# Three single PSUM banks for the statistics' scores, two for the output's, two for the experts' steps

### What does this kernel compute?

```python
def step(carry, kv):                       # over the 32 key blocks of 64, for 16 heads
    o, m, l = carry
    kj, vj = kv
    s = jnp.einsum('bhnqd,bhkd->bhnqk', qb, kj) * scale
    m_new = jnp.maximum(m, s.max(axis=-1))
    p = jnp.exp(s - m_new[..., None])
    alpha = jnp.exp(m - m_new)
    l_new = alpha * l + p.sum(axis=-1)
    o_new = (alpha[..., None] * o + jnp.einsum('bhnqk,bhkd->bhnqd', p, vj)) / l_new[..., None]
    return ((o_new, m_new, l_new), None)
...
h1 = jax.nn.gelu(jnp.einsum('bth,efh->btef', x, w1) + b1, approximate=False)
expert_outputs = jnp.einsum('btef,ehf->bteh', h1, w2) + b2      # 8 experts, the top 2 of a token are kept
...
xn = _layernorm(x, axis=-1)
x = x + _L1_attn_ref(xn, ...) + _L1_ffn_ref(xn, ...)
```

### Which lines change?

The eight PSUM banks are dealt out anew. Halves of `s` scores (512 columns, one bank) take banks 0, 1, 2 in rotation, and each half waits for the reader of the half three before it. Where both halves of a step lie in adjacent banks (two steps of three) VectorE and ScalarE read them with one instruction as before; for every third step (banks 2 and 0) each reads them with two instructions of 512 columns. `o`, `turn` and `X` share one unit, banks 3 and 4. The output accumulates in bank 5, and `U` and `D` have two slots, banks 6 and 7, where they had three.

```diff
-                    if kind in ("s", "o", "turn", "X"):
-                        n = count["unit"] = count.get("unit", -1) + 1
-                        key = ("unit", n % 2)
+                    if kind in ("o", "turn", "X"):
+                        key = ("unit", 3)
                     elif kind in ("U", "D"):
                         n = count["slot"] = count.get("slot", -1) + 1
-                        key = ("slot", n % 3)
+                        key = ("slot", 6 + n % 2)
...
+                def s_parts(n):
+                    return [(0, 2, 2 * n % 3)] if n % 3 != 1 else [(0, 1, 2), (1, 1, 0)]
+                s_reads = list(itertools.accumulate([0] + [len(s_parts(n)) for n in range(64 * NPAIR)]))
+
+                def s_read(m):
+
+                    n, c = divmod(m, 2)
+                    return s_reads[n] + (1 if len(s_parts(n)) == 1 else c + 1)
...
                             for c in range(2):
                                 k0 = (2 * hh + c) * CW
-                                mm = t.matmul(unit(place[st], c * CW, (c + 1) * CW), QA[par][u % 2][:, qt * 128:(qt + 1) * 128],
+                                m = 2 * nth[st] + c
+                                if m >= 3:
+                                    t.wait_ge(es_done, s_read(m - 3))
+                                mm = t.matmul(bank(m % 3), QA[par][u % 2][:, qt * 128:(qt + 1) * 128],
                                               KA[par][u % 3][:, k0:k0 + CW], start=True, stop=True)
                             mm.then_inc(s_mm, 1)
...
-                            s.activation(es[n % 2][:], unit(place[st]), AF.Exp, bias=rn[:, n % 4:n % 4 + 1]).then_inc(es_done, 1)
+                            for c, w, b in s_parts(n):
+                                s.activation(es[n % 2][:, c * CW:(c + w) * CW], unit(b, 0, w * CW), AF.Exp,
+                                             bias=rn[:, n % 4:n % 4 + 1]).then_inc(es_done, 1)
...
-                            v.tensor_reduce(bass.AP(m, c0, [[NQ, 128], [1, 16], [1, 1]]),
-                                            unit(place[st]).rearrange("p (b k) -> p b k", k=64), axis=AX.X, op=ALU.max)
+                            for c, w, b in s_parts(n):
+                                v.tensor_reduce(bass.AP(m, c0 + 8 * c, [[NQ, 128], [1, 8 * w], [1, 1]]),
+                                                unit(b, 0, w * CW).rearrange("p (b k) -> p b k", k=64), axis=AX.X, op=ALU.max)
```

More of the change, by code:

```diff
@@ L1 @@
+import itertools
 import numpy as np
@@ L1409, in woven_stage @@
                     holder[key] = st
-                vacated = {"s": es_done, "o": p_done, "turn": bt, "X": x_cp, "U": h_ev, "D": y_ev}
+                vacated = {"o": p_done, "turn": bt, "X": x_cp, "U": h_ev, "D": y_ev}
                 WBASE = [32] * 6 + [0] * 2
                 def unit(i, a=0, b=2 * CW):
-                    return psum[:, i * 2 * CW + a:i * 2 * CW + b]
+                    return psum[:, i * CW + a:i * CW + b]
                 def unit16(i, p0=0, p1=128):
-                    return psum[p0:p1, i * 2 * CW:(i + 1) * 2 * CW].bitcast(BF16)
+                    return psum[p0:p1, i * CW:(i + 2) * CW].bitcast(BF16)
                 def slot(i):
-                    return bank(5 + i, 0, 256)
+                    return bank(i, 0, 256)
+                def s_parts(n):
[4 more added lines that the diff above has]
+                    return s_reads[n] + (1 if len(s_parts(n)) == 1 else c + 1)
                 def chunk_rows(vis):
@@ L1584, in _ @@
                                 c0 = kt * 128 + par * 64
-                                mm = t.matmul(bank(4, 0, CW, 64 * par, 64 * par + 64), V[u % 2][:, c0:c0 + 64],
+                                mm = t.matmul(bank(5, 0, CW, 64 * par, 64 * par + 64), V[u % 2][:, c0:c0 + 64],
                                               PT[n % 3][:, par * CW:(par + 1) * CW], start=(kt == 0),
@@ L1706, in _ @@
                             n = nth[st]
-                            v.wait_ge(es_done, n + 1)
+                            v.wait_ge(es_done, s_reads[n + 1])
                             v.tensor_reduce(bass.AP(sg[par], qt * NBLK + hh * 16, [[NQ, 128], [1, 16], [1, 1]]),
@@ L1758, in _ @@
                                 v.wait_ge(ot_st[n % 2], 16 * (n // 2))
-                            v.tensor_copy(ots[n % 2][:], bank(4)).then_inc(ot_ready, 1)
+                            v.tensor_copy(ots[n % 2][:], bank(5)).then_inc(ot_ready, 1)
                         elif kind == "X":
```

### Where does the old version spend its time?

One profiled execution on the slowest core, in us unless ns is written; L12 is line 12 of the kernel. 1 busy time (PEld: TensorE's weight loads), 2 busy tenths in 40 slices (PEclk: granted clock), 3 DMA queues, 4 the chain that ended last, 5 costly groups with the idle time before them and its releaser, 6 DMA issues. The chain is left out here.

```text
span 4246.0 us, 65150 instructions; the slowest of 8 cores (4201.9 to 4246.0 us)
## 1 busy us (share of the span) xinstructions
PE 3337.1 (79%) x22540; PEld 2121.7 (50%) x22884; DVE 2194.9 (52%) x3204; ACT 1865.6 (44%) x2286; POOL 771.4 (18%) x794
## 2 busy tenths in 40 slices
PE   4688587688788978877787777887787887788976
PEld 2335365566333456654454544554454554456652
DVE  3442121122355367667667767666676677661015
ACT  1201011111121145556666666666666676675540
POOL 2001222222111022211111111111111111112212
PEclk8899799899999989999999999999999999999988
DMA  7053867852553637543452541233543535446339
GB/s 183 25 131 98 159 136 159 157 120 65 142 194 131 152 90 151 111 105 72 104 107 63 112 106 36 53 79 94 122 105 78 115 93 113 93 103 145 94 105 324
DMA packets 181578, 491.07 MB, mean 116 GB/s; under 512 B 79527, under 2 KB 88391, under 8 KB 156560
## 3 DMA queue, kind: packets, MB, share of 16 engines
q0 software_dynamic: 93776, 264.28, 33.5%
q1 hardware_dynamic: 87488, 222.62, 15.0%
HBM read 1249.74 MB, written 134.74 MB: 326 GB/s over the span
## 5 line engine op out<-in xcount | busy, mean ns | idle before, releaser
L1633 ACT ACTIVATE es<-psum,rn 128x1024 f32<-128x1024 f32 x512 | 570.0, 1114 | 773.2 <-DVE rn L1702 772.6
L1607 PE MATMUL psum<-l_xgt,wA 128*128 128x256 bf16 x5888 | 800.6, 285 | 29.8 <-DVE l_y L1782 17.0
L1699 DVE TENSOR_REDUCE mx<-psum 128x16 f32<-128x1024 f32 x512 | 626.6, 1224 | 379.1 <-PE psum L1558 373.9
L1619 PE MATMUL psum<-wA,l_h 128*128 128x256 bf16 x5888 | 719.0, 277 | 43.2 <-ACT hraw L1654 42.4
L136 POOL DMA_INDIRECT wA<-l1w,wrow x368 | 368.0, 1000 | 2046.3 <-PE psum L1607 1288.8
L1607 PEld LDWEIGHTS psum<-l_xgt,wA 128*128 128x128 bf16 x5888 | 579.5, 102 | 264.5 <-issue 115.4
L1619 PEld LDWEIGHTS psum<-wA,l_h 128*128 128x128 bf16 x5888 | 573.4, 99 | 191.3 <-issue 84.0
L1708 DVE TENSOR_REDUCE sg<-es 128x16 f32<-128x1024 f32 x512 | 623.5, 1218 | 11.6 <-ACT es L1633 7.9
L1647 ACT ACTIVATE pt<-psum 128x1024 bf16<-128x1024 f32 x512 | 522.6, 1021 | 66.7 <-PE psum L1574 66.2
L1558 PE MATMUL psum<-ka,qa 128*128 128x512 bf16 x876 | 284.3, 393 | 293.7 <-ACT es L1633 270.5
L1654 ACT ACTIVATE hraw<-psum,l_b 128x256 f32<-128x256 f32 x736 | 337.8, 475 | 106.8 <-PE psum L1607 106.6
(11 more groups left out here) (260 smaller groups left out, 2953.1 us busy)
## 6 DMA issues: line engine op xcount, KB each, us to landing
s_y<-e_y SPq DMA_DIRECT2D x46, 512.0 KB, 3.0
s_yp<-l_y SPq DMA_DIRECT2D x46, 512.0 KB, 5.7
l_y<-s_yp SPq DMA_DIRECT2D x46, 512.0 KB, 4.4
s_y<-l_y SPq DMA_DIRECT2D x46, 512.0 KB, 5.0
wA<-shared POOLq DMA_DIRECT2D x12, 1024.0 KB, 24.8
s_xgt<-l_xgt SPq DMA_DIRECT2D x23, 512.0 KB, 4.9
l_xgt<-s_xgt SPq DMA_DIRECT2D x23, 512.0 KB, 4.6
n_xr<-x SPq DMA_DIRECT2D x16, 512.0 KB, 9.3
```

The source lines that it names most:

```text
L1607: mm = t.matmul(slot(place[st]), wA[:, w0:w0 + 128], xgt[vis % 2][:, k * 256:(k + 1) * 256], start=(k == 0), stop=(k == KT - 1))
L1619: mm = t.matmul(slot(place[st]), h[vis % 2][:, fm * 256 + tl * 128:fm * 256 + (tl + 1) * 128], wA[:, w0:w0 + 256], start=(fm == 0), stop=( ...
L1633: s.activation(es[n % 2][:], unit(place[st]), AF.Exp, bias=rn[:, n % 4:n % 4 + 1]).then_inc(es_done, 1)
L1699: v.tensor_reduce(bass.AP(m, c0, [[NQ, 128], [1, 16], [1, 1]]), unit(place[st]).rearrange("p (b k) -> p b k", k=64), axis=AX.X, op=ALU.max)
```

### How long did it take before?

| what | us |
|---|---|
| median of 3 runs (least, greatest) | 4257.24 (4250.43, 4380.12) |
| the profiled execution's own time | 4247.72 |
| its span on the slowest core (all eight: 4201.9 to 4246.0) | 4246.0 |
| TensorE busy, whole span | 3337.1 (79%) |
| VectorE busy | 2194.9 (52%) |
| ScalarE busy | 1865.6 (44%) |
| TensorE busy in 1550 to 1700 (no `o` yet) | 124.86 of 150 |
| TensorE busy in 2800 to 3100 (all kinds of step) | 238.61 of 300 |
| VectorE, ScalarE busy in 2800 to 3100 | 202.89, 188.35 of 300 |

### What happened to the run time?

The kernel now needs 2.6% more time.

The changed kernel is slower: 1.0257 times the kernel before, 95% interval 1.0129 to 1.0385 (executions of 4338.94 and 4383.84 us against 4248.22, 4250.43 and 4257.24 us). That it is slower is clear of noise; whether by more than 2% the interval leaves open. The profiled execution took 4383.84 us, its slowest core 4382.0 us, and the cores 4286.6 to 4382.0 us (before 4201.9 to 4246.0 us).

What follows compares the result with a forecast made beforehand. It took TensorE as the fullest engine, idle about a fifth of the woven stage, mostly before statistics steps. Terms -30 + 45 + 5 = +20 us on 4257 us; it predicted 4275 us, 8 chances in 10 for 4200 to 4345 us.

Steps and rivals of the forecast that it cites:

- +45 (opening): First 75 beats: with two slots the third experts' step waits for the first's eviction, 1.2 us on about half, 45 us lost.
- +5 (an added wait of TensorE between the two score matmuls): Statistics steps: the added wait between the two matmuls of 512 steps costs 5 us.
- I keep 30 us: Woven stage, waits for the exponential: most of about 85 us is eaten by evictions behind the same exponential; 30 us stay gained.
- a gain of up to 85 us: Woven stage, 235 gaps before statistics steps: first halves no longer wait for the exponential, 235 x (0.2 + 0.17) us at most.
- mostly hidden: Split reads on 171 steps: cost VectorE and ScalarE some 0.1 us each, mostly hidden.
- The way to the faster side: Long middle: scores-maximum-exponential loop sets the beat; 85 and 60.5 us return, start loses little, about 4150 us; over 2% faster: 0.10.

### Why was the prediction wrong?

The prediction was 4275 us, with a range of 4200 to 4345 us; the executions took 4338.94 and 4383.84 us, 1.0257 of before. Its sum was -30 (middle) + 45 (opening) + 5 (an added wait of TensorE between the two score matmuls) = +20 us; the stages gave +15.0 (beats 75 to 511), +73.0 (beats 0 to 75) and, where it had nothing, +15.8 (the end, without statistics steps), together +103.8. The largest error is the middle's, 45 us.

**The main cause of the outcome is the lost third slot for the experts' steps.** With two slots alone and all else as before the three stages took 83.9 us more, of the 103.8 that the change cost, and 56.6 of that in the opening. Giving the changed kernel its third slot back for the first 75 beats took 58.4 us off the opening. And it costs what it does because ScalarE's list has the exponential ahead of the evictions: with two slots, moving each exponential behind two evictions brought the opening from 396.4 to 334.9 us, and with that order the third slot was worth 10.1 us in place of 56.6.

**The middle: the step that failed is "I keep 30 us".** It held that most of a gain of up to 85 us at the wait for the exponential would be eaten by evictions behind that exponential, and 30 us kept. The wait fell from 267.4 to 166.7 us, by 100.7 us on the slowest core. Of these, 21.4 us came back as busy time of the scores' matmuls, whose halves no longer overlap once they are released apart, so about 79 us were gained: that half of the step was right. But several waits took it, where the prediction counted one: 40.7 us for evictions of up steps, 33.5 more for `o` behind the copies of `turn` and `X` that now share its only unit, 14.7 more for `o` behind the exponential before it, and 12.3 more for `X`; some smaller waits went. As means of 8 cores TensorE's idle time fell by 10.5 us and its busy time rose by 25.4. With two slots alone the middle took 17.9 us more. With the split reads alone, which the prediction called "mostly hidden" at 0.1 us each (ScalarE's cost 0.15, VectorE's 0.06), it took 14.8 us more and the scores waited 12.9 us longer for the exponential (mean of 8 cores); the interval of that whole kernel, 0.9999 to 1.0060, still touches no change. If the parts add up, which no run shows, the rotation and the shared unit gave about 18 us (15.0 - 17.9 - 14.8). What each of these two is worth was not tried.

**The opening: right mechanism, too small a size (+45 said, +73.0 measured).** The prediction saw that the third experts' step must wait for the first one's eviction behind the exponential, and priced it at 1.2 us on half of the 75 beats. With two slots alone TensorE's idle time rose by 45.4 us (mean of 8 cores), the sum as said, but by a partly lucky product: on the slowest core 45 waits for evictions, of 2.0 us on average, in place of 27 of 1.8 us. Those 27, 47.6 us in all, could be read in the trace of the kernel before; the prediction's rows held only 5.2 us of them. Two things had no price. The matmuls ran longer: TensorE was busy 11.2 us more with two slots alone and 19.9 us more with the whole change, at a mean granted clock of 0.927 and 0.913 in place of 0.945. And the rest of the change, the scores that now follow the exponential, their split reads, and `turn` and `X` on one unit, was named in part and cost 14.6 us when the opening had its third slot.

**The last part was left out.** It took 15.8 us more, 9.4 of it with two slots alone. The new wait is again one for evictions by ScalarE: 6.4 us in the changed kernel and 6.2 us with two slots alone, where there was none before (means of 8 cores). The wait for VectorE's eviction of a down step, which in turn waits for a load from memory, is the largest of this stage, but rose little, from 19.4 to 22.4 us; the slowest core's 28.4 in place of 17.0 us is not typical. The other 6.4 us weren't tried by themselves. 2.8 of them stand in the trace as a wait of the output's scores for the copy of `turn`, in the one unit that they share.

**The added wait between the two matmuls** (5 us said) was not isolated. The scores' matmuls were busy 27.1 us more over the kernel (284.3 to 311.4 us), which is the closed gap turned in part into busy time.

**The way to the faster side** had the loop scores, maximum, exponential, scores set the beat of the middle. The wait in that loop did shrink by over a third, and the beat did not shorten, so the loop alone does not set it.

### What carries over to other kernels?

Before taking a buffer from a producer, look at what stands ahead of its consumer in the consuming engine's list: in an engine that works in order, a buffer is held not for the 0.48 us of its own read but until everything listed ahead has had its turn. The cheap remedy may be the order rather than the buffer: in the opening it was worth as much as the slot (61.5 and 56.6 us). And price each stage by itself; the wait that the change aimed at lived in the middle, the loss came mostly from the first eighth of the woven part, where that wait was almost absent (3.2 us). And compare idle and busy time as well as waits: in the middle the wait aimed at fell by 100.7 us and TensorE's whole idle time by 15.2 (slowest core).

### What did the runs show of the hardware?

More idle time in the opening (the first 75 beats) came with a lower mean granted clock (1 is the full level, 2.4 GHz; the other level is half of it) and with more busy time for the same matmuls. Means of 8 cores of one execution each:

```
                                        idle us   busy us   granted clock
three slots, evictions listed first       48.5     276.3       0.957
two slots, evictions listed first         53.2     281.7       0.942
before                                    57.4     282.4       0.945
split reads alone                         59.5     285.8       0.934
changed, three slots in the opening       64.5     289.9       0.931
two slots alone                          102.8     293.6       0.927
changed                                  110.5     302.3       0.913
```

With two slots alone 45.4 us of added idle time were paid for by a quarter again, 11.2 us, in the busy time of the same matmuls. The fall is not in proportion to the idle time: from 57.4 to 64.5 us of it the clock went from 0.945 to 0.931, and from 64.5 to 102.8 us only to 0.927. In the two changed kernels part of the busy time is that the halves of the scores no longer overlap (at most 5.4 us on the slowest core of the last, 37.3 to 42.7).

Splitting a 1024-column read of PSUM in two cost ScalarE 0.15 us and VectorE only 0.06 us of busy time each time. Two matmuls of 512 columns released together overlap in the profile, whose matmul ends are modelled: a pair took 0.59 us, a single one 0.38. The 876 recorded ones were busy 284.3 us, and 311.4 us in the kernel that releases them apart, at 393 and 394 ns each.
